# A graph kernel: group addresses by one register load, zeros stored by another engine, a norm's residual in two halves

## What was changed

Three things. The bases of a group's tiles, before one register load for each tile (for the windows between the issues), now come by one call that loads them all, on GpSimd, SyncE and ScalarE, in the message passes and in attention. The zeros of the first pass are issued by ScalarE's queue at the end of its step. In the first norm the residual of a block is added in two halves, the first of which waits for half of the rows of the buffer's previous block to be normed; ScalarE takes the root of the next block ahead of its last two rows.

```diff
--- before.py
+++ after.py
@@ -83,7 +83,7 @@
 
     @property
     def returned(self):
-        return tuple(j for u in self.returned_parts for j in PARTS[u])
+        return tuple(sorted(j for u in self.returned_parts for j in PARTS[u]))
 
     @property
     def accumulated(self):
@@ -821,9 +821,13 @@
         wait_for_scatters(s, pool, b, n_pairs + runs)
 
 
-def load_base(g, eng, i, b, j):
-
-    return eng.value_load(g.bases[0:1, bass.ds((i + b * g.PAIRS) * TILES + j, 1)], min_val=0, max_val=g.N - WINDOW)
+def load_bases(g, eng, i, b, streams):
+
+    first, n = streams[0], len(streams)
+    assert tuple(streams) == tuple(range(first, first + n))
+    _, bases = g.nc.values_load_multi_w_load_instructions(
+        g.bases[0:1, bass.ds((i + b * g.PAIRS) * TILES + first, n)], [eng.engine], min_val=0, max_val=g.N - WINDOW)
+    return dict(zip(streams, bases))
 
 
 def gather_and_add_windows(g, s, pool, runs, gathers, window, n_pairs, plan):
@@ -832,7 +836,7 @@
     def add_group(i, b):
         if not plan.accumulated:
             return
-        bases = {j: load_base(g, pool, i, b, j) for j in plan.accumulated}
+        bases = load_bases(g, pool, i, b, plan.accumulated)
         pool.wait_ge(s["result_ready"][b], i + runs + 1)
 
         wait_for_scatters(s, pool, b, i + runs, plan.accumulated)
@@ -868,7 +872,7 @@
 def load_bands(g, s, sp, runs, i, b, table, bands, plan):
 
 
-    bases = {j: load_base(g, sp, i, b, j) for j in plan.returned}
+    bases = load_bases(g, sp, i, b, plan.returned)
     for j in plan.returned:
         sp.wait_ge(s["scattered"][b][j], 16 * (i + runs))
         gate(g, sp)
@@ -892,9 +896,9 @@
 
     sp.wait_ge(s["target_rows_picked"][b], i + runs)
     gate(g, sp)
+    bases = load_bases(g, sp, i, b, plan.picked)
     for j in plan.picked:
-        base = load_base(g, sp, i, b, j)
-        sp.dma_start(windows[b][:, chunks_of(b, j), :].rearrange("p c f -> p (c f)"), window_of(table, base, b, j)
+        sp.dma_start(windows[b][:, chunks_of(b, j), :].rearrange("p c f -> p (c f)"), window_of(table, bases[j], b, j)
                      ).then_inc(s["windows_loaded"][b], 16)
 
 
@@ -1030,19 +1034,18 @@
                     lambda b, j: [source(b, j), target(b, j)] if j in plan.fetched else [source(b, j)],
                     window_result_of, PAIRS, plan))
 
+        def zero(eng, i, b):
+            if zeros is not None:
+                eng.dma_start(rows_of(g.attn_sums, i * 2 * GROUP + b * GROUP, GROUP, TILES),
+                              zeros).then_inc(s["zeros_stored"], 16)
+
         @block.sync
         def _(sp):
-            def zero(i, b):
-                if zeros is not None:
-
-                    sp.dma_start(rows_of(g.attn_sums, i * 2 * GROUP + b * GROUP, GROUP, TILES),
-                                 zeros).then_inc(s["zeros_stored"], 16)
-
             def general(sp):
                 for i in loop(sp, 0, PAIRS):
                     for b in range(2):
                         load_offsets(g, s, sp, runs, i, b, g.offset_table, offsets, "same_ready")
-                        zero(i, b)
+                        zero(sp, i, b)
 
             def windowed(sp):
                 def step(i, b, with_bands):
@@ -1215,7 +1217,7 @@
             def copy_window_sums(i, b):
 
                 n = (i + runs) * 2 + b
-                bases = {j: load_base(g, act, i, b, j) for j in plan.returned}
+                bases = load_bases(g, act, i, b, plan.returned)
                 if plan.accumulated:
                     wait_for_scatters(s, act, b, i + runs, plan.accumulated)
                     for j in plan.accumulated:
@@ -1249,6 +1251,7 @@
                         numbers_after(*ahead(i, b, 1))
                     if not first:
                         copy_window_sums(*ahead(i, b, -1))
+                    zero(act, i, b)
 
                 copy_sources(0, 0)
                 numbers_after(0, 0)
@@ -1440,15 +1443,17 @@
 
         @block.vector
         def _(dve):
-            def add_residual(n, i, b, last, kept):
-                dve.wait_ge(s["sums_loaded"][b], i * 16 + 16)
-                if not kept:
-                    dve.wait_ge(s["x_loaded"][b], (i - g.EARLY // 2) * 16 + 16 * (len(pieces) if last else 1))
-
-                dve.wait_ge(s["normed"][b], i)
-                dve.scalar_tensor_tensor(out=total[b][:, :], in0=sums_in[b][:, :], scalar=0.0,
-                                         in1=block_of(g, kept, n, x_in[b]),
-                                         op0=ALU.max, op1=ALU.add).then_inc(s["residual_added"][b], 1)
+            def add_residual(n, i, b, last, kept, h):
+                if h == 0:
+                    dve.wait_ge(s["sums_loaded"][b], i * 16 + 16)
+                    if not kept:
+                        dve.wait_ge(s["x_loaded"][b], (i - g.EARLY // 2) * 16 + 16 * (len(pieces) if last else 1))
+
+                dve.wait_ge(s["half_normed" if h == 0 else "normed"][b], i)
+                cols = slice(h * HALF, (h + 1) * HALF)
+                return dve.scalar_tensor_tensor(out=total[b][:, cols], in0=sums_in[b][:, cols], scalar=0.0,
+                                                in1=block_of(g, kept, n, x_in[b])[:, cols],
+                                                op0=ALU.max, op1=ALU.add)
 
             def measure_rows(n, i, b):
                 dve.wait_ge(s["residual_added"][b], i + 1)
@@ -1464,41 +1469,53 @@
                                          in1=inverse[b][:, :, :], op0=ALU.mult,
                                          op1=ALU.mult).then_inc(s["shifts_ready"], 1)
 
-            def body(n, i, b, then):
+            def body(n, i, b, last, kept, then):
+                add_residual(n, i, b, last, kept, 1).then_inc(s["residual_added"][b], 1)
                 measure_rows(n, i, b)
                 if then:
-                    add_residual(*then)
+                    add_residual(*then, 0)
                 find_shifts(n, b)
 
-            add_residual(0, 0, 0, False, KEPT)
-            for first, end, kept in ((0, g.EARLY // 2 - 1, KEPT), (g.EARLY // 2 - 1, g.EARLY // 2, NOT_KEPT),
-                                     (g.EARLY // 2, g.BLOCKS // 2 - 1, NOT_KEPT)):
+            add_residual(0, 0, 0, False, KEPT, 0)
+            for first, end, kept, following in ((0, g.EARLY // 2 - 1, KEPT, KEPT),
+                                                (g.EARLY // 2 - 1, g.EARLY // 2, KEPT, NOT_KEPT),
+                                                (g.EARLY // 2, g.BLOCKS // 2 - 1, NOT_KEPT, NOT_KEPT)):
                 for i in loop(dve, first, end):
-                    body(i * 2, i, 0, (i * 2 + 1, i, 1, False, KEPT if first < g.EARLY // 2 else NOT_KEPT))
-                    body(i * 2 + 1, i, 1, (i * 2 + 2, i + 1, 0, False, kept))
-            body(g.BLOCKS - 3, g.BLOCKS // 2 - 1, 0, (g.BLOCKS - 2, g.BLOCKS // 2 - 1, 1, False, NOT_KEPT))
-            body(g.BLOCKS - 2, g.BLOCKS // 2 - 1, 1, (g.BLOCKS - 1, g.BLOCKS // 2, 0, True, NOT_KEPT))
-            body(g.BLOCKS - 1, g.BLOCKS // 2, 0, None)
+                    body(i * 2, i, 0, False, kept, (i * 2 + 1, i, 1, False, kept))
+                    body(i * 2 + 1, i, 1, False, kept, (i * 2 + 2, i + 1, 0, False, following))
+            n, i = g.BLOCKS - 1, g.BLOCKS // 2
+            body(n - 2, i - 1, 0, False, NOT_KEPT, (n - 1, i - 1, 1, False, NOT_KEPT))
+            body(n - 1, i - 1, 1, False, NOT_KEPT, (n, i, 0, True, NOT_KEPT))
+            body(n, i, 0, True, NOT_KEPT, None)
 
         @block.scalar
         def _(act):
             def body(n, i, b, last, kept):
                 x1_rows = block_of(g, kept, n, x1[b])
+
+                def norm_rows(first, end):
+                    for r in range(first, end):
+                        row = slice(r * D, (r + 1) * D)
+                        last_row = act.activation(x1_rows[:, row], total[b][:, row], ACT.Identity,
+                                                  bias=minus_mean[b][:, r, :], scale=inverse[b][:, r, :])
+                    return last_row
+
+                act.wait_ge(s["shifts_ready"], n + 1)
+
+                if not kept:
+                    act.wait_ge(s["x1_stored"][b], i * 16)
+                norm_rows(0, ROWS // 2).then_inc(s["half_normed"][b], 1)
+                norm_rows(ROWS // 2, ROWS - 2)
+                if not last:
+                    find_root(n + 1)
+                norm_rows(ROWS - 2, ROWS).then_inc(s["normed"][b], 1)
+
+            def find_root(n):
                 act.wait_ge(s["row_moments"], n + 1)
-
-                act.wait_ge(s["shifts_ready"], n)
                 act.activation(root[:, :, :], row_moments[:, :, 1:2], ACT.Sqrt,
                                bias=g.eps_col[:, 0:1]).then_inc(s["rooted"], 1)
-                act.wait_ge(s["shifts_ready"], n + 1)
-
-                if not kept:
-                    act.wait_ge(s["x1_stored"][b], i * 16)
-                for r in range(ROWS):
-                    row = slice(r * D, (r + 1) * D)
```

(25 more changed lines are left out.)

## The computation

```python
for _ in range(3):
    e = relu(concat([h[src], h[dst]]) @ Wm1 + bm1) @ Wm2 + bm2
    h = relu(concat([h, segment_sum(e, dst)]) @ Wn + bn)
x = layernorm(x + h)
# attention: K[src] * Q[dst] * E per edge, exp of the clipped sum, V weighted,
# segment sums over dst, batch norm, feed-forward, batch norm
x = layernorm(x + transformer_layer(x))
```

## Baseline

| | before |
| --- | --- |
| median of 3 runs (lowest to highest) | 5119.58 us (5114.56 to 5128.23) |
| profiled execution: its own time, its span | 5122.5 us, 5120.9 us |
| busy share of TensorE matmul, VectorE, ScalarE, GpSimd | 84%, 58%, 31%, 53% |
| bytes moved, mean rate | 985.03 MB, 192 GB/s |
| first norm: first to last row statistics | 3188.5 to 3429.0 us |

### One profiled run, no edit

The page is one execution under the profiler, slowest core; times in us unless marked ns, Lnnn a source line. Parts: engine busy times, 40 slices in busy tenths (PEclk is TensorE's granted clock), DMA queues, the critical chain, the costliest instruction groups (busy, mean ns, idle before and its releaser), DMA issues. The chain is left out here.

```text
span 5120.9 us, 120584 instructions
## 1 busy us (share of the span) xinstructions
PE 4314.7 (84%) x27168; PEld 3409.4 (67%) x27168; DVE 2968.2 (58%) x7996; ACT 1599.6 (31%) x3348; POOL 2697.2 (53%) x2995
## 2 busy tenths in 40 slices
PE   7799999988899999888999997009999997679953
PEld 6677777768677777686777775008888887544433
DVE  3355555543455555434555555767777775866587
ACT  2222222213122222232222222654444443333366
POOL 1366666631666666415666664117888887000034
PEclk9999999999999999999999998559999999989955
DMA  7777777779677777696777776678999998640357
GB/s 260 235 199 200 200 198 201 199 191 314 168 182 182 180 179 182 172 314 178 183 181 183 180 182 163 213 265 179 188 186 189 186 186 156 208 148 0 104 204 278
DMA packets 817014, 985.03 MB, mean 192 GB/s; under 512 B 112487, under 2 KB 692134, under 8 KB 816934
## 3 DMA queue, kind: packets, MB, share of 16 engines
q1 hardware_dynamic: 488582, 520.95, 34.1%
q0 software_dynamic: 197968, 375.28, 33.7%
q10 hardware_dynamic: 130384, 87.88, 5.4%
HBM read 615.49 MB, written 368.18 MB: 192 GB/s over the span
## 5 line engine op out<-in xcount | busy, mean ns | idle before, releaser
L768 POOL DMA_INDIRECT gathered_m<-sums,numbers_m x980 | 952.9, 972 | 313.7 <-issue 312.5
L1201 ACT ACTIVATE hidden_m<-ps_hidden_m,bm_col 128x512 f32<-128x512 f32 x294 | 202.0, 687 | 1350.5 <-PE ps_hidden_m L1085 1350.5
L1095 PE MATMUL ps_msg_m<-Wm2n_sb,hidden_m 128*128 128x128 f32 x4704 | 580.1, 276 | 45.2 <-issue 44.3
L1095 PEld LDWEIGHTS ps_msg_m<-Wm2n_sb,hidden_m 128*128 128x128 f32 x4704 | 548.3, 192 | 59.4 <-issue 59.0
L768 POOL DMA_INDIRECT gathered_m<-in_x_dram,numbers_m x490 | 479.3, 978 | 162.9 <-issue 162.0
L1081 PE MATMUL ps_hidden_m<-turned_m,Wm_sb 128*128 128x512 f32 x1176 | 556.0, 595 | 0.0
L1085 PE MATMUL ps_hidden_m<-turned_m,Wm_sb 128*128 128x512 f32 x1176 | 552.6, 592 | 0.0
L1157 PE MATMUL ps_sum_m<-messages_m,spread_m 128*128 128x128 f32 x4410 | 540.8, 275 | 2.3 <-DVE messages_m L1284 2.3
L1157 PEld LDWEIGHTS ps_sum_m<-messages_m,spread_m 128*128 128x128 f32 x4410 | 515.8, 192 | 4.4 <-DVE messages_m L1284 2.9
L1284 DVE TENSOR_TENSOR messages_m<-ps_msg_m,bm2n_all 128x512 f32<-128x512 f32 x294 | 203.4, 692 | 538.0 <-PE ps_msg_m L1095 538.0
L842 POOL DMA_DIRECT2D sums<-window_sums_m x294 | 292.9, 996 | 420.4 <-ACT window_sums_m L1224 373.2
(11 more groups left out here) (191 smaller groups left out, 7566.1 us busy)
## 6 DMA issues: line engine op xcount, KB each, us to landing
bands_m<-sums SPq DMA_DIRECT2D x441, 128.0 KB
sums<-window_sums_m POOLq DMA_DIRECT2D x294, 192.0 KB
sums<-window_sums_m ACTq DMA_DIRECT2D x441, 128.0 KB
sums_in_u<-sums SPq DMA_DIRECT2D x98, 512.0 KB, 4.4
sums<-new_sums_u POOLq DMA_DIRECT2D x98, 512.0 KB, 4.6
near_offsets_m<-near_table SPq DMA_DIRECT2D x294, 128.0 KB
windows_m<-sums SPq DMA_DIRECT2D x294, 128.0 KB
bands_m<-sums SPq DMA_DIRECT2D x441, 64.0 KB
```

The costliest lines, as they stand in the source:

```text
L768: pool.indirect_dma_start(out=into, out_offset=None, in_=table, in_offset=bass.IndirectOffsetOnAxis(ap=index, axis=0)).then_inc(s["gathere ...
L1095: mm = pe.matmul(ps_msg[:, j * D:(j + 1) * D], hidden[m][:, j * P:(j + 1) * P], g.Wm2n_sb[:, m, :], start=(m == 0), stop=(m == 1))
L1201: act.activation(hidden[0][:, :], ps_hidden[0][:, :], ACT.Relu, bias=g.bm1_col[:, 0:1]).then_inc(s["hidden_ready"][0], 1)
```

## Timing with the edit

Change in run time: -1.5%.

The median fell from 5121.1 to 5043.66 us (four runs each); the ratio is 0.9847, with a 95% interval of 0.9833 to 0.9861. That is 77 us less, where 92 were forecast.

The account below looks back on a forecast made before the run. SyncE's queue was taken to bound the first message pass, TensorE after the change. 5119.6 less 63 (first pass), 5 (second pass) and 24 (first norm) gave about 5028 us, 8 in 10 between 4998 and 5066.

Parts of the forecast that it names:

- SyncE is the pacemaker of the first pass: First message pass: SyncE's queue, issuing without room for a wait, sets the pace while TensorE idles 35 of 700 us.
- TensorE takes over at the third pass's rate: First message pass: 5194 matmuls go from 5.81 to 6.29 per us, 894 to 826 us; 68 us less, put at 63.
- Four register loads at 0.58 us and a store of 0.36 us: First message pass: four of six register loads and the zero store leave SyncE's period, some 2.3 us of 9.
- A register load was taken to have a fixed price: SyncE's program: each register load priced at 0.58 us, by the windows' 2.66 us against 1.50 of the bands.
- The second pass may give 5 us, attention 0: Second message pass may give 5 us; attention about 0, as GpSimd's own work fills 388 of 450 us.
- The first norm saves 24 us: First norm: VectorE runs almost without waits, about 4.4 us a block for 5.07; 28 early blocks save 18 us, later some 6.
- the second term: First norm: the 21 later blocks move half as many bytes again and should save some 6 us.
- The zeros in ScalarE's queue could delay the band returns: First message pass: late returns make a group 9.7 us instead of 9.1, 59 us more, 5155 us in all; slower 0.03.

## Review

### Why the prediction was right, and where it was wrong

The main cause of the measured outcome: in the first message pass SyncE's own program set the pace, at 9.07 us a group without a single wait from 300 to 1000 us, against the 8.44 us that TensorE needs; the change made it short enough to wait 0.97 us a group. The first pass went from 879.8 to 818.5 us, 61.3 of the 74.9 us between the two traces.

- **SyncE is the pacemaker of the first pass; TensorE takes over at the third pass's rate, 63 us less.** This held: 61.3 us, and all three passes now take 818.5 us. With the offsets load moved ahead of the band loads and nothing else, the kernel was slower (ratio 1.0023), as VectorE's wait for the offsets only turned into waits for windows and bands. With the zero stores moved whole into the second pass, the first took 822.6 us and the second 886.0 in place of 821.8.
- **Four register loads at 0.58 us and a store of 0.36 us, some 2.3 us, leave SyncE's period.** This step failed. The two terms add up to 2.7 us; 2.3 are the loads alone. And SyncE's program, its loads at their shortest, went from 8.57 to 7.46 us, 1.11 us: 0.47 for the store and 0.60 for the loads. The 0.58 us were the price of a load with its register arithmetic and range check. A load of three addresses takes 0.67 us where one takes 0.27, and the arithmetic (0.15 us) and the check (0.02 us) of every address remain. The forecast of the pass came out because 0.63 us, from 9.07 to 8.44, were enough to reach TensorE's pace; this much was luck, as the saving was less than half of what was counted on.
- **A register load was taken to have a fixed price.** It has none here. With the zero stores alone moved to ScalarE's queue the kernel took what it took before (ratio 1.0001, 0.9984 to 1.0017): SyncE's loads grew from 2.09 to 2.58 us a group, those ahead of its window transfers to a mean of 0.60 us each, up to 1.60, as ScalarE now issued its returns and zeros in step with SyncE's issues. With the loads alone joined the first pass went to 857.7 us (the kernel's ratio 0.9932, some 35 us), a joined load taking 1.11 us in the median. Only both together left SyncE time to spare: then it waits for the band returns, its band loads begin 2.4 us behind ScalarE's returns (median, 300 to 1000 us) where it was 0.0 with the stores alone moved and 0.4 with the loads alone joined, and a joined load takes 0.67 us. That the distance shortens the loads is argued from the traces, not shown by a run of its own, and it is not all of it: with the offsets load moved ahead the band loads began 4.1 us behind the returns, and the loads stretched still (2.28 us a group). That the place of an issue matters is shown: the zero store on ScalarE, three ScalarE instructions earlier in the step than the change has it and with six single loads, gave 850.0 us for the first pass in place of 881.7.
- **What a load waits for in such a burst was not settled.** In the run with the zeros alone moved its mean time grew with the transfers that both queues had begun to issue in the 3 us before it, from 267 ns behind one to 860 behind five and 969 behind seven (758 behind eight). In the kernel before (369 ns behind three, 302 behind five) and with the loads joined (1145 behind four, 905 behind six) the same count does not order them, so the count alone is not the cause. The Trainium skill, "Perfetto Trace Analysis", section "DMA Instruction — HWDGE (DVE, Sync)", says that the sequencers which issue such transfers share the block that generates descriptors, and that it is locked for one of them at a time. In the run with the zeros alone moved SyncE's issues themselves hardly lengthened, 0.33 us in the median and 0.38 at most; whether register loads wait for that lock no run here shows.
- **Moving a store to a queue with more time.** The Trainium skill, "Perfetto Trace Analysis", section "DMA Optimizations", says that balancing transfers over the engines that can issue them may help if generating descriptors is the bottleneck. Here the issuing queue's whole program was, with eight issues at 2.7 us of its 9.07 us a group, and the help depended on the place: at the end of ScalarE's step the moved store gave 0, early in the step 30 us of the first pass (879.8 to 850.0).
- **The second pass may give 5 us, attention 0.** The second pass gave 3.3: in the kernels whose second pass is that of the kernel before it took 819.2 to 823.0 us, with the loads joined 818.5 both times. Attention took 874.6 us for 868.8, though GpSimd and SyncE issue fewer register loads there; the six kernels of the experiments lie from 869.6 to 872.7, one of them with the joined loads (871.5). So up to 3.9 of the 5.8 us may be how much attention varies, and no run explains the rest.
- **The first norm saves 24 us, 18 in the early blocks and 6 in the later, as VectorE stops waiting for ScalarE's last rows.** The mechanism was right and the second term mis-sized. The norm gave 17.9 us: 16.3 within the early blocks, now at 4.44 us each in place of 5.07, and 2.5 within the later, less 0.9 at the seams. In the later blocks ScalarE ran into a new wait, 23.1 us of 80, for the store of the rows normed two blocks earlier. These blocks move more than the early ones (305 GB/s against 240), and they ran at 304 GB/s before the change already, which fits transfers as their limit; that the stores land late for that reason is argued, not shown. With the norm alone changed it took 230.0 us for 245.6.
- **The zeros in ScalarE's queue could delay the band returns and lengthen a group to 9.7 us.** Nothing of it came to pass with the whole change: TensorE was busy in all 700 us looked at, and SyncE had 0.97 us a group to spare for the returns. With the zero stores alone moved the gain was lost by another way than the one feared: SyncE waited for no return, but its register loads lengthened by the 0.5 us that the store had cost it.

The total was forecast at 5028 us and measured at 5043.66. Of the 15 us between the forecast and the measured saving, 6 are the norm and 6 attention by the traces, and the rest small shares of passes and node updates.

### What to carry to other kernels

An issuing queue that never waits can be the pacemaker, though the profile counts none of its work as busy: look for its waits first, then add up its instructions per iteration with the gaps between them (here 6.8 and 2.3 us, together the 9.07 of a group) and compare with the period of the engine that would take over. Do not price its instructions as constants: a queue's register loads can lengthen by as much as an edit saves when another queue's issues come to stand beside them, so measure the parts alone and together, since here 0 and 22 us of the first pass alone (879.8 to 881.7 and to 857.7) made 61 with both. Moving a transfer to a quieter queue is two decisions, which queue and where in its step.

### What the runs showed of the hardware that was not expected

On SyncE a register load of one address took 0.27 us (median), one of three 0.67, and one of four only 0.30 (0.34 on GpSimd). View of the register loads in attention, 3650 to 4100 us, kernel after (four addresses each):

```profile
L828 POOLq TENSOR_LOAD <-bases x50: 333/337/426, 3650.4 to 4091.3; - x50
L828 SPq TENSOR_LOAD <-bases x50: 294/301/390, 3650.7 to 4091.8; - x50
```

So the joined load in the passes, with three addresses, cost more than one of four in attention. Why is open, and a load of four in the passes was not tried. The Trainium skill, "DMA: Bandwidth & Descriptors", section "Latency and other measured facts", gives a floor of about 600 ns for `tensor_load`; the shortest TENSOR_LOAD of one address here took 261 ns, so the measurement decides. And none of these loads has a constant length: in the first pass single ones reached 1.60 us (zero stores alone moved to ScalarE) and joined ones 2.29 us (loads alone joined), with no semaphore to wait for.
